# Feed-forward of a pre-norm block as seven block products in place of eight

**Profiler page.** How to read it: one execution, slowest core, us unless ns; L and a number is a source line. 1 busy time by engine, 2 the same in 40 slices (tenths; PEclk the granted TensorE clock), 3 DMA queues, 4 the chain that set the end, 5 groups by cost and what they waited for, 6 DMA issues and landing times.

```text
span 2610.6 us, 26043 instructions; the slowest of 8 cores (2602.6 to 2610.6 us)
## 1 busy us (share of the span) xinstructions
PE 2548.9 (98%) x11708; PEld 1146.8 (44%) x11708; DVE 214.7 (8%) x242; ACT 287.6 (11%) x262; POOL 273.4 (10%) x184
## 2 busy tenths in 40 slices
PE   5899999999999999999998999999999999999999
PEld 2344444444444444444433444444444444444444
DVE  4411100000000000000153111000000000000000
ACT  3211110000000000000031111000000000000000
POOL 0000111111111111111000001111111111111110
PEclk9899999999999999999998999999999999999999
DMA  8164699888888888888952467999999999999994
GB/s 147 19 95 65 69 90 83 73 75 79 79 73 75 81 76 74 77 81 113 149 93 33 69 90 68 77 78 75 77 80 71 79 78 74 79 75 76 85 96 66
DMA packets 635723, 208.38 MB, mean 80 GB/s; under 512 B 594400, under 2 KB 631264, under 8 KB 635616
## 3 DMA queue, kind: packets, MB, share of 16 engines
q0 software_dynamic: 629568, 188.76, 79.8%
q1 hardware_dynamic: 4608, 16.78, 2.1%
q10 hardware_dynamic: 1440, 1.19, 0.2%
HBM read 387.06 MB, written 8.39 MB: 151 GB/s over the span
## 4 chain that ended last, share of the span: by engine, by line
PE 94%; DMA 2%; DVE 2%; ACT 1%; issue 0%; ACTq 0%; DVEq 0%; POOLq 0%
PE ps L358 34%; PE ps L348 32%; PE ps L338 9%; PE ps L368 8%; PE ps L331 8%; DMA wb<-h1T 2%; PE ps L297 2%; DMA bias_sb<-biasc 1%; PE ps L285 1%; DVE v_sb L458 0%; DVE u_sb L395 0%; PE ps L306 0%; DVE u_sb L455 0%; PE ps L310 0%; DVE stat L421 0%
## 5 line engine op out<-in xcount | busy, mean ns | idle before, releaser
L348 PE MATMUL ps<-u_sb,wb 128*128 128x512 bf16 x4096 | 884.9, 379 | 2.3 <-DMA wb<-h1T 2.2
L358 PE MATMUL ps<-v_sb,wb 128*128 128x512 bf16 x4096 | 884.4, 379 | 0.0
L348 PEld LDWEIGHTS ps<-u_sb,wb 128*128 128x128 bf16 x4096 | 400.6, 98 | 486.2 <-issue 3.7
L358 PEld LDWEIGHTS ps<-v_sb,wb 128*128 128x128 bf16 x4096 | 400.8, 98 | 483.3
L331 PE MATMUL ps<-v_sb,wb 128*128 128x512 bf16 x1024 | 238.9, 385 | 16.0 <-DVE v_sb L458 15.9
L338 PE MATMUL ps<-v_sb,wb 128*128 128x512 bf16 x1024 | 234.8, 383 | 0.0
L368 PE MATMUL ps<-u_sb,wb 128*128 128x512 bf16 x1024 | 221.3, 379 | 0.0
L245 POOL DMA_DIRECT2D wb<-h1T x64 | 107.2, 1676 | 779.6 <-PE ps L348 665.3
L249 POOL DMA_DIRECT2D wb<-h2T x64 | 107.3, 1676 | 776.8 <-PE ps L358 679.7
L466 DVE SCALAR_TENSOR_TENSOR x_sb<-ps,s_sb,x_sb 128x1024 f32<-128x1024 f32 x16 | 20.5, 1283 | 1899.3 <-PE ps L368 1899.3
L331 PEld LDWEIGHTS ps<-v_sb,wb 128*128 128x128 bf16 x1024 | 100.5, 98 | 144.1 <-issue 27.1
(11 more groups left out here) (48 smaller groups left out, 247.1 us busy)
## 6 DMA issues: line engine op xcount, KB each, us to landing
wb<-h1T POOLq DMA_DIRECT2D x64, 1024.0 KB, 23.4
wb<-h2T POOLq DMA_DIRECT2D x64, 1024.0 KB, 17.6
wb<-w1T POOLq DMA_DIRECT2D x16, 1024.0 KB, 8.9
wb<-w2T POOLq DMA_DIRECT2D x16, 1024.0 KB, 14.1
wb<-w3T POOLq DMA_DIRECT2D x16, 1024.0 KB, 13.2
x_sb<-xT SPq DMA_DIRECT2D x16, 512.0 KB, 6.8
outT<-x_sb SPq DMA_DIRECT2D x16, 512.0 KB, 4.9
wb<-wT POOLq DMA_DIRECT2D x4, 1024.0 KB, 20.1
```

The costliest lines, as they stand in the source:

```text
L348: m = e.matmul(out_of(g_h1(o), h), w128(c, 18 + o, i), u_th(i, h), start=(i == 0), stop=(i == NH - 1))
L358: m = e.matmul(out_of(g_h2(o), h), w128(c, 50 + o, i), v_th(i, h), start=(i == 0), stop=(i == NH - 1))
```

**Old kernel.**

| quantity | before |
|---|---|
| time, median of 3 runs | 2612.98 us (2610.83 to 2617.15) |
| the profiled execution's own time | 2612.45 us |
| its span on the slowest core | 2610.6 us |
| TensorE matmuls busy | 2548.9 us (98%), 11,708 matmuls |
| VectorE busy | 214.7 us (8%) |
| ScalarE busy | 287.6 us (11%) |
| GpSimd busy (issuing DMA) | 273.4 us (10%) |
| HBM read | 387.06 MB |
| share of TensorE in the chain that ended last | 94% |
| mean granted TensorE clock | 0.993 |

**Computes.**

```python
# x: (8, 2048, 1024) f32; W: (1024, 1024); w1, w2: (4096, 1024); h1, h2: (4096, 4096); w3: (1024, 4096)
# the feed-forward's weights are -1, 0 or 1, each output feature has a scale s
def attn(x, W, bias):                 # no attention: a projection, then a running sum over the features
    return cumsum(einsum('bsh,oh->bso', x, W) + bias, axis=-1)
def tlin(x, w, s):
    return einsum('bsi,oi->bso', x, w) * s
def ffn(x):
    h = silu(tlin(x, w1, s1)) * tlin(x, w2, s2)
    h = gelu(tlin(h, h1, sh1))
    h = gelu(tlin(h, h2, sh2))
    return tlin(h, w3, s3)
x = x + attn(layernorm(x), W, bias)
x = x + ffn(layernorm(x))
```

**Patch.** Each weight matrix and each activation is split into 2x2 blocks: weights A by halves of outputs and inputs, activations B by halves of inputs and of a chunk's tokens. In place of the eight block products, seven are made, of these operands (the Winograd form of Strassen's method):

- weights: S1 = A21+A22, S2 = S1-A11, S3 = A11-A21, S4 = A12-S2
- activations: T1 = B12-B11, T3 = B22-B12, T2 = T3+B11, T4 = B21-T2 (up to the sign of T4's product)
- products in the order issued: 1 (A11 B11), 6 (S2 T2), 5 (S1 T1), 2 (A12 B21), 7 (S3 T3), 3 (S4 B22), 4 (A22 T4)

A unit is one output tile of 128 features in each of the two feature halves by 1,024 tokens: 7x16 matmuls in h1, h2 and w3, 7x8 in a pair of w1/w2 tiles (w1 and w2 are the two output halves of one product). Products 1 and 2 add up in PSUM tile A, 6, 7 and 4 in B, 5 and 3 in D. Between them, ScalarE copies product 1 out of A, and VectorE reads B and D four times to add the running sums. VectorE makes the S blocks of each weight group (128x2048) and the T blocks (128x8192 a layer) in bf16. In w1/w2, ScalarE makes both halves of silu, and GpSimd multiplies gate and value. The outputs B12 and B22 of a layer are written to HBM tile by tile and read back in its last unit. Weights are laid out on the host in blocks whose rows are 2,048 contiguous f32 values; they pass through two sets of four blocks.

The statistics, projection and second statistics of both chunks now run first. The running sum over features is folded into the projection's weights by a scan on VectorE, so the triangular matmuls go; GpSimd adds the result to x. The residual goes to HBM and comes back at w3.

```diff
+ORDER = (1, 6, 5, 2, 7, 3, 4)
+CHAIN_OF = {1: "A", 2: "A", 6: "B", 7: "B", 4: "B", 5: "D", 3: "D"}
+OPENS = (1, 6, 5)
...
+            def spill(n, k):
+                c, i = divmod(n, NU)
+                j = (i - 16) % 16
+                m = hidden_upto(n)
+                if j < 15:
+                    e.wait_ge(a_c22, m)
+                    e.dma_start(out=sp22[:, j * HT:(j + 1) * HT], in_=stage22(k)).then_inc(s_st22[k % 2], 16)
+                    e.wait_ge(a_c12, m + 2 * pairs_upto(n))
+                    e.dma_start(out=sp12[:, j * HT:(j + 1) * HT], in_=stage12(k)).then_inc(s_st12[k % 2], 16)
+                    return
+                nxt = NEXT[layer_of(i)]
+                done = 15 * (m // 16)
+                for t in range(2):
+                    e.wait_ge(s_st12[t], 16 * ((done + 1 - t) // 2))
+                e.wait_ge(s_pe, PE_AT["P", n, 1])
+                e.dma_start(out=opnd(c, nxt, "B12", 0, 15), in_=sp12[:, 0:15 * HT]).then_inc(s_b12, 16)
+                for t in range(2):
+                    e.wait_ge(s_st22[t], 16 * ((done + 1 - t) // 2))
+                e.wait_ge(s_pe, PE_AT["P", n, 6])
+                e.dma_start(out=opnd(c, nxt, "B22", 0, 15), in_=sp22[:, 0:15 * HT]).then_inc(s_b22, 16)
...
+            def refill(q):
+                if q + 2 >= NCH * NQ:
+                    return
+                n = last_unit(q)
+                e.wait_ge(s_pe, PE_AT["P", n, 7])
+                load(q + 2, 2)
+                load(q + 2, 0)
+                e.wait_ge(s_pe, PE_AT["P", n, 3])
+                load(q + 2, 1)
+                e.wait_ge(s_pe, PE_AT["P", n, 4])
+                load(q + 2, 3)
...
-        def _(e):
-            def wait_place(n):
-                if n >= 4:
-                    e.wait_ge(s_mm, mm_of((n - 4) // NW, load_end((n - 4) % NW)))
...
+                    e.wait_ge(v_c22, doubled(n))
+                    e.wait_ge(a_c12, hidden_upto(n) + 2 * pairs_upto(n))
+                    for h, name in enumerate(("B12", "B22")):
+                        e.tensor_tensor(opnd(c, "h1", name, p), half(gate1, h), half(c22_big, h), MUL).then_inc(g_u1, 1)
+                    e.wait_ge(v_c21, doubled(n))
+                    for h, name in enumerate(("B11", "B21")):
+                        e.tensor_tensor(opnd(c, "h1", name, p), half(gate0, h), half(c21_big, h), MUL).then_inc(g_u0, 1)
+                    if p % 2 == 1:
+                        refill(NQ * c + p // 2)
+                for i in range(16, NU):
+                    refill(group_of(NU * c + i))
...
-                        m = e.matmul(out_of(g, h), w512(c, o // 4, i, o % 4), u_th(i, h),
+                        m = e.matmul(half(bank(("H", c, o)), h), w_cum(i)[:, o * P:(o + 1) * P], half(xbf(c, i), h),
                                      start=(i == 0), stop=(i == ND - 1))
-                m.then_inc(s_mm, 1)
...
+                        for k in range(4):
+                            j = ((2 * (pr % 2) + h) * 4 + k) * P
+                            m = e.matmul(half(bank_of(n, p), h), lhs(q, p)[:, j:j + P], rhs_first(c, p, k),
+                                         start=(p in OPENS and k == 0), stop=(k == 3), skip_group_check=True)
...
+            def unit(n):
+                c, i = divmod(n, NU)
+                q = group_of(n)
+                for p in ORDER:
+                    weights_ready(n, p)
+                    chain_ready(n, p)
+                    for k in range(16):
+                        if i in (16, 32, 48):
+                            operand_ready(n, p, k)
+                        m = e.matmul(bank_of(n, p)[:, 0:HT], lhs(q, p)[:, k * P:(k + 1) * P],
+                                     opnd(c, layer_of(i), RHS[p], k),
+                                     start=(p in OPENS and k == 0), stop=(k == 15), skip_group_check=True)
+                    m.then_inc(s_pe, 1)
...
-                    wait_load(c, 18 + o)
-                    for i in range(NH):
-                        if o == 0:
-                            e.wait_ge(s_evv, NV * c + 21 + i)
-                        for h in range(2):
-                            m = e.matmul(out_of(g_h1(o), h), w128(c, 18 + o, i), u_th(i, h),
-                                         start=(i == 0), stop=(i == NH - 1))
-                    m.then_inc(s_mm, 1)
-                for o in range(NH):
-                    wait_bank(c, g_h2(o))
...
+                n = last_unit(q - 1) if q else None
+                if k == 1:
+                    if q:
+                        e.wait_ge(s_pe, PE_AT["P", n, 5])
+                    e.wait_ge(w[2], 16 * (q // 2 + 1))
+                    e.wait_ge(w[3], 16 * (q // 2 + 1))
+                    e.tensor_tensor(ssum(1), blk(q, 2), blk(q, 3), ADD).then_inc(v_S[1], 1)
+                elif k == 2:
+                    if q:
+                        e.wait_ge(s_pe, PE_AT["P", n, 6])
...
+            def t3(c, layer, k0, k1):
+                e.tensor_tensor(opnd(c, layer, "T3", k0, k1), opnd(c, layer, "B22", k0, k1),
+                                opnd(c, layer, "B12", k0, k1), SUB).then_inc(v_T[3], 1)
...
+            def first_layer(c, pr):
+                n = NU * c + pr
+                A, B, D = bank_of(n, 1), bank_of(n, 6), bank_of(n, 5)
+                e.wait_ge(s_pe, PE_AT["P", n, 6])
+                e.wait_ge(a_s1, plain_upto(n))
+                if n:
+                    e.wait_ge(a_c12, hidden_upto(n - 1) + 2 * pairs_upto(n - 1))
+                e.tensor_tensor(u2_big(c), B[:, :], s1_big(c), ADD).then_inc(v_u2, 1)
+                e.wait_ge(s_pe, PE_AT["P", n, 5])
+                e.wait_ge(a_s1s, 2 * (pairs_upto(n) + outs_upto(n)))
+                for h in range(2):
+                    e.scalar_tensor_tensor(half(q_big(c), h), half(D, h), scale2(pr, h), half(s1s_big(c), h),
+                                           MUL, ADD).then_inc(v_q, 1)
+                e.wait_ge(s_pe, PE_AT["P", n, 7])
+                e.wait_ge(v_q, doubled(n))
+                if n:
+                    e.wait_ge(g_u1, 2 * pairs_upto(n - 1))
+                if pr == 0 and c:
+                    for b in range(4):
+                        e.wait_ge(s_out[b], 64)
+                for h in range(2):
+                    e.scalar_tensor_tensor(half(c22_big, h), half(B, h), scale2(pr, h), half(q_big(c), h),
+                                           MUL, ADD).then_inc(v_c22, 1)
+                if pr % 2 == 1:
+                    weight_sum(group_of(n) + 1, 1)
+                    weight_sum(group_of(n) + 1, 2)
+                e.wait_ge(s_pe, PE_AT["P", n, 3])
+                e.wait_ge(v_u2, n + 1)
+                e.tensor_tensor(u2_big(c), D[:, :], u2_big(c), ADD).then_inc(v_c12, 1)
+                e.wait_ge(s_pe, PE_AT["P", n, 4])
+                if n:
+                    e.wait_ge(g_u0, 2 * pairs_upto(n - 1))
+                for h in range(2):
+                    e.scalar_tensor_tensor(half(c21_big, h), half(B, h), scale2(pr, h), half(s1s_big(c), h),
+                                           MUL, ADD).then_inc(v_c21, 1)
+                if pr % 2 == 1:
+                    weight_sum(group_of(n) + 1, 3)
+                    weight_sum(group_of(n) + 1, 4)
+                if pr in (7, 11, 15):
+                    part = (pr - 7) // 4
+                    k0, k1 = ((0, 8), (8, 12), (12, 16))[part]
+                    e.wait_ge(g_u1, 2 * pairs_upto(n))
...
+                    if part == 0 and c == 0:
+                        e.wait_ge(s_xnst, 16)
+                        e.wait_ge(s_pe, PE_AT["SS", 2, 1])
+                    t3(c, "h1", k0, k1)
+                    e.wait_ge(g_u0, 2 * pairs_upto(n))
+                    t2(c, "h1", k0, k1, t_no(c, 0, part))
+                    t1(c, "h1", k0, k1)
+                    if pr == 15:
+                        t4(c, "h1", t_no(c, 0, 2))
...
+                q = group_of(n)
+                last = i % 16 == 15
+                nxt, l = NEXT[layer_of(i)], i // 16
+                m = hidden_upto(n)
+                e.wait_ge(s_pe, PE_AT["P", n, 6])
+                e.wait_ge(a_s1, plain_upto(n))
+                e.wait_ge(a_c12, m - 1 + 2 * pairs_upto(n))
+                e.tensor_tensor(u2_h, B, s1_h, ADD).then_inc(v_u2, 1)
+                e.wait_ge(s_pe, PE_AT["P", n, 5])
+                if i == 16:
+                    e.wait_ge(g_u1, 2 * pairs_upto(n))
+                if m > 1:
+                    e.wait_ge(a_c22, m - 1)
+                e.tensor_tensor(q_h, D, s1_h, ADD).then_inc(v_q, 1)
+                weight_sum(q + 1, 1)
+                weight_sum(q + 1, 2)
+                if last:
+                    e.wait_ge(s_b12, 16 * (2 * c + l))
+                    e.wait_ge(s_b22, 16 * (2 * c + l))
+                    t3(c, nxt, 0, 15)
+                e.wait_ge(s_pe, PE_AT["P", n, 7])
+                e.wait_ge(v_q, doubled(n))
+                e.tensor_tensor(q_h, B, q_h, ADD).then_inc(v_c22, 1)
+                e.wait_ge(s_pe, PE_AT["P", n, 3])
```

(181 more changed lines are left out.)

880 lines of the change are left out of this document (510 added, 370 removed).

**After the run.** Run time went down by 6.4%.

The changed kernel takes 2446.47 us (median of 4 runs, three of them between 2445.5 and 2447.28) against 2613.83 us on the same chip: a ratio of 0.9358, 95% interval 0.934 to 0.9377. It is 6.4% faster, and 21 us above the forecast range. The later runs were made on chips where the kernel before took 2619.28 to 2647.77 and 2621.18 to 2646.05 us, and where the changed kernel itself was not timed; so their effects are read from the waits in their traces first, and from their times second.

The account below looks back on a forecast made before the run. TensorE was taken to bound the kernel, so only fewer matmuls or new waits count: 2613 - 317 + 10 + 36 + 24, less some 10 us of waits between chunks, is 2356. Predicted 2350 us, range 2305 to 2425.

Parts of the forecast that it names:

- Fewer matmuls: Feed-forward issues 9,856 matmuls in place of 11,264 and 60 triangular ones go: 1,468 at 0.2157 us, 317 us saved.
- a unit of h1 or h2: A hidden unit takes TensorE 24.2 us and VectorE some 8 us beside it, so no loss.
- Waits in w1/w2: In w1/w2, TensorE waits 10 us in all for VectorE's reads and 36 us over two chunks for T sums.
- 10 for reads: In w1/w2, the seventh product waits for VectorE's PSUM reads, 0.3 us a pair, 10 us in all.
- The operand sums after pairs 7, 11 and 15: w1/w2's T sums wait for GpSimd's multiplications and hold TensorE some 5, 4 and 9 us, 36 us over two chunks.
- GpSimd's multiplications: In w1/w2, no row gave their price; estimated at less than twice VectorE's 0.68 us each.
- Layer changes: At four later layer changes, spilled halves (4 MB) come back beside 4 MB of weights: 6 us each, 24 us.
- Start and statistics: Idle about the same in total, one start fewer against new scans and operand sums; the sum takes off some 10 us.

**Why the prediction was wrong.**

**Outcome and main cause.** The kernel became 167 us faster by its spans (2610.6 to 2444.0 us), not the 263 us forecast. The 1,468 saved matmuls are worth 317 us at 0.2157 us each, as forecast, since h1 and h2 run with no wait inside a layer. Of that, 150 us are given back: 121 us are new waits, 17 us the clock, 12 us idle time without a name. The main cause is that TensorE now waits for VectorE, whose work goes in program order. The largest part is w1 with w2: 77.0 us of waits, where the kernel before had none once its first tile was through. There VectorE makes the block sums and normalises the second chunk between the five sums that free TensorE's next products, and GpSimd holds it up. Moving two sets of sums by one pair, spreading that normalisation over pairs without weight sums, and taking sixteen additions back from GpSimd, with nothing left out, gave 2410.3 us against 2446.5 us (ratios to the kernel before 0.9163 and 0.9358).

The forecast's sum was 2356 us, 90 us below the measured time. Of these 90 us, 31 lie in w1/w2, 22.5 in the start and the statistics, 16.9 in the clock, 7.4 at the layer changes and in w3, and 12.2 have no name.

**Fewer matmuls, 317 us: right.** So was the claim that a unit of h1 or h2 costs nothing but its 24.2 us of matmuls: VectorE is 37% busy there. (The stretch from which the forecast read 0.2157 us holds the rest of h1, all of h2 and nearly all of w3, not h1 alone; the figure is the same.)

**Waits in w1/w2, forecast 46 us (10 for reads, 36 for the operand sums): 77.0 us. This is the step that failed, and the largest miss.** The operand sums after pairs 7, 11 and 15 were put at 5, 4 and 9 us; TensorE waited 10.2, 7.0 and 8.6 in the first chunk. Two things were missing. First, those pairs are odd: they carry four weight sums too, so the whole set comes on top; with the first two sets made one pair later, in an even pair, those waits were 5.1 and 1.9 us. Second, GpSimd's multiplications were priced as their own time only (under twice 0.68 us; they took 1.34 and 1.59 in the mean), not as time in which VectorE's operations stand still: with the multiplications of gate and value given to VectorE, which made 82 us of work more for it, w1/w2 waited 13 us less. The wait of 8.6 us at the end of w1/w2 is for GpSimd's last multiplications themselves; with them on VectorE it was 4.5 us. And one piece of work was not in the sum at all: the second chunk's normalisation in pairs 1 to 4, 5.7 + 1.9 + 5.7 + 1.9 = 15.2 us of waits; placed on pairs 2, 4 and 6, which have no weight sums, it left 9.0 us up to pair 6.

**Layer changes, forecast 24 us: 28.5 us, and 2.9 us more in w3.** The mechanism was right: in the last unit of a layer VectorE's operand sum waits for the halves written to HBM to come back. With only 7 of 15 tiles of each read back (the rest left out), the waits of 28.5 us fell to 2.5 us and the kernel to 2423.1 us.

**Start and statistics, forecast 10 us shorter: 12.5 us longer.** The forecast took off 10 us without a row for it; its own reading of the idle time came to "about the same in total". Having one start in place of two was no gain. The first matmul came at 39.2 us in place of 28.0: ahead of its cast of x VectorE makes the eight running sums, from 21.0 to 38.4 us, though the first tile of x lay there by 23.1 us; and the 4 MB of projection weights load ahead of x, whose last tile landed at 38.0 us in place of 27.7. Which of the two costs how much no run shows. TensorE waited 19.3 us before w1/w2, as VectorE had fallen behind by then: with GpSimd's additions of 2.6 us running, its 0.69 us operations took 2.8 us. With the additions on VectorE the stretch from the first matmul to w1/w2 was 7.7 us shorter, but 15.9 of the 19.3 us stayed, with VectorE at its own work for 14.9 of them.

The Trainium skill, page "SBUF — State Buffer", section "Who interferes with whom", has a reason for this stretching: a VectorE instruction with two SBUF inputs contends with a GpSimd instruction that reads SBUF, a cast in a two-port mode does too, and the ports they share are an exclusive lock; of the two-port modes it says that whichever issues first holds it for the whole instruction and the other fully blocks. This trace agrees: 2.83 us for an operation of 0.69 us begun 0.3 us into an addition of 2.59 us.

The Trainium skill, page "GPSIMD Engine Reference", section 3.1, gives 4,497 ns for an addition of 2,048 f32 columns on GpSimd, by which 512 columns would be some 1.1 us, an estimate; the multiplications here took 1.34 and 1.59 us with VectorE at work beside them.

**The clock, not in the forecast: 16.9 us.** TensorE's busy time beyond 0.2157 us a matmul is 40.4 us, against 23.5 before. After the wait of 6.7 us at a layer change, the granted clock is at its lower level of 1.2 GHz (0.50), and 32 matmuls take 9.60 us; later 32 take 7.07 us. Two stretches of the changed kernel, before and after that wait, with the clock as the third number from the end:

```profile
790.00:806.00 16.00, 15.89 (x74) 7.27 (x75) 3.74 (x4) 0.75 (x2) 1.05 (x2) 1.00 1.03 281
813.00:817.00 4.00, 3.72 (x9) 1.34 (x10) 4.00 (x3) 1.33 (x2) 0.00 (x0) 0.50 0.43 85
```

So this wait costs 2.5 us more than itself. After the other waits of over 5 us from w1/w2 on, the next 40 matmuls took 1.7 to 2.9 us more than 0.2157 us each, by the same rows of the trace. The remaining 12.2 us of difference are idle time that no wait names, and stay open.

**What to carry to other kernels.**

When a bounding engine is relieved by giving work to others, price their work pair by pair, not by average load: VectorE was 48% busy overall and still held TensorE for 118 us after the first matmul. Put sums that nobody needs yet into the periods that have room, and ahead of every in-order queue list what stands between one release of the bounding engine and the next. Before moving elementwise work from VectorE to GpSimd, ask what VectorE does at the same time: here it had bf16 work with both inputs in SBUF, and the move saved nothing (13 us more of waits in w1/w2 with the multiplications on GpSimd than on VectorE).

**What the hardware showed that was not expected.**

- A VectorE operation with both inputs in SBUF, or a cast, and one of GpSimd's exclude each other instruction by instruction: a centring of 0.69 us took 2.8 us, a cast went from 0.687 to 1.331 us in the mean, a 2,048-column bf16 sum from 1.22 to 2.18 us. VectorE's f32 operations with one input in PSUM did not change: 20 of the 32 first sums of a pair ran beside a multiplication, and both kinds took 1.22 us.
- A running sum over 1,024 columns takes VectorE 2.25 us, an addition of 1,024 f32 columns 1.2 us.
- With weight rows of 8 KB in HBM the DMA packets went from 635,723 to 86,429 (the spills and the residual are in the second number too), and the software queue's share of the DMA engines from 79.8% of 2610.6 us to 42.2% of 2444.0 us, for about the same bytes (188.76 and 184.57 MB written).
